# Wide attention: values projected first, two places of top-k ticks at a group's opening, inverse sums spread by transfers

**Profile.** One profiled execution on the slowest core, in us unless ns is written; L12 is line 12 of the kernel. 1 busy time (PEld: TensorE's weight loads), 2 busy tenths in 40 slices (PEclk: granted clock), 3 DMA queues, 4 the chain that ended last, 5 costly groups with the idle time before them and its releaser, 6 DMA issues. The chain is left out here.

```text
span 5789.3 us, 83299 instructions
## 1 busy us (share of the span) xinstructions
PE 4469.0 (77%) x30341; PEld 2878.0 (50%) x30341; DVE 4009.6 (69%) x8423; ACT 2738.6 (47%) x6039; POOL 1903.5 (33%) x1563
## 2 busy tenths in 40 slices
PE   4554578998677779999777678999777677999766
PEld 2333345666434455666533454666533453666334
DVE  6999957888786746888787646888787645223630
ACT  2444425766254533667345442666445351554333
POOL 2666612444322421444323430444243430000001
PEclk7566689999788889999888799999888798999888
DMA  3000001000311120000211130000131111000312
GB/s 127 12 12 26 1 22 25 19 13 15 59 18 66 43 98 22 16 19 15 53 18 57 51 105 22 13 13 13 29 52 36 64 42 44 11 11 13 61 67 70
DMA packets 113332, 213.58 MB, mean 37 GB/s; under 512 B 25728, under 2 KB 70632, under 8 KB 109552
## 3 DMA queue, kind: packets, MB, share of 16 engines
q1 hardware_dynamic: 104736, 190.94, 12.1%
q0 software_dynamic: 6144, 16.79, 0.9%
q10 hardware_dynamic: 2048, 0.53, 0.0%
HBM read 154.38 MB, written 49.73 MB: 35 GB/s over the span
## 5 line engine op out<-in xcount | busy, mean ns | idle before, releaser
L1536 DVE MAX8 vals<-work 128x8 f32<-128x128 f32 (+7 forms) x1536 | 1082.7, 746 | 0.2
L1926 POOL TENSOR_SCALAR keep<-ssb,vals 128x128 bf16<-128x128 f32 (+7 forms) x512 | 875.1, 1721 | 0.0
L1553 DVE MATCH_REPLACE8 work<-vals,work 128x128 f32<-128x128 f32 (+7 forms) x1024 | 752.2, 742 | 0.0
L480 PE MATMUL ring<-ident,pr 128*128 128x128 f32 x2031 | 431.7, 334 | 400.0 <-POOL pr L1931 363.3
L1913 POOL TENSOR_TENSOR pool_step<-ones 128x2 f32<-128x2 f32 x256 | 49.6, 194 | 2045.1 <-DVE vals L1536 2042.6
L585 PE MATMUL pA<-SC 128*128 128x512 f32 (+3 forms) x1536 | 616.0, 510 | 70.5 <-ACT SC L1219 34.1
L1931 POOL TENSOR_TENSOR pr<-keep,pr 128x128 f32<-128x128 bf16 (+7 forms) x512 | 647.6, 1285 | 0.0
L1536 DVE MAX8 vals<-ssb 128x8 f32<-128x128 f32 (+7 forms) x512 | 361.0, 746 | 297.0 <-ACT ssb L1146 296.7
L480 PEld LDWEIGHTS ring<-ident,pr 128*128 128x128 f32 x2031 | 296.8, 171 | 532.9 <-POOL pr L1931 388.7
L1685 DVE TENSOR_REDUCE nmax<-pA 128x1 f32<-128x512 f32 (+7 forms) x512 | 384.3, 751 | 251.9 <-PE pA L586 251.5
L1158 ACT ACTIVATE prT<-ring 128x512 f32<-128x512 f32 (+1 forms) x675 | 336.2, 500 | 359.0 <-PE ring L480 357.9
(11 more groups left out here) (262 smaller groups left out, 8568.3 us busy)
## 6 DMA issues: line engine op xcount, KB each, us to landing
SC<-in_w SPq DMA_DIRECT2D x64, 512.0 KB, 7.1
stage<-parts SPq DMA_DIRECT2D x384, 64.0 KB, 2.4
parts<-SC SPq DMA_DIRECT2D x72, 256.0 KB, 2.8
SC<-parts SPq DMA_DIRECT2D x144, 128.0 KB, 7.7
SC<-in_wqkv SPq DMA_DIRECT2D x32, 384.0 KB, 2.9
rows_out<-SC SPq DMA_DIRECT2D x92, 128.0 KB, 1.7
SC<-rows_in SPq DMA_DIRECT2D x20, 512.0 KB, 3.9
SC<-in_ffn_we SPq DMA_DIRECT2D x4, 2048.0 KB, 10.2
```

What stands on the lines that cost most here:

```text
L480: mm = pe.transpose(r[:, blk % 4 * P:blk % 4 * P + P], pr0[:, p % 2, blk * P:blk * P + P], ident[:, :])
L1536: m = v.max(vals0[:, y, i, 8 * n:8 * n + 8], src[:, lo:hi])
L1553: done[i] = cht.mark(v.match_replace(out=work0[:, lo:hi], in_to_replace=vals0[:, y, i, 8 * n:8 * n + 8], in_values=src[:, lo:hi], imm_valu ...
L1926: pool.tensor_scalar(keep0[:, lo:hi], ssb0[:, p % 2, lo:hi], vals0[:, p % 2, i, TOPK - 1:TOPK], None, ALU.is_ge).then_inc(s["k"], 1)
```

**Old kernel.**

- median of three runs: 5786.15 us
- profiled execution: 5791.26 us, span 5789.3 us
- TensorE matmul busy: 4469.0 us (77%)
- VectorE busy: 4009.6 us (69%)
- ScalarE busy: 2738.6 us (47%)
- GpSimd busy: 1903.5 us (33%)
- wide attention beside ticks, first sequence: 901 to 1449 us of the span
- wide attention of the last sequence, without ticks: to about 5349 us of the span

**Task.**

```python
def _L1_attn_ref(x, W_qkv, b_qkv, W_out, b_out):
    qkv = x @ W_qkv + b_qkv
    qkv = qkv.reshape(B, S, 3 * NUM_HEADS, HEAD_SIZE)
    Q = qkv[:, :, :NUM_HEADS, :]
    K = qkv[:, :, NUM_HEADS:2 * NUM_HEADS, :]
    V = qkv[:, :, 2 * NUM_HEADS:, :]
    scores = jnp.einsum('bqhi,bkhi->bhqk', Q, K) / jnp.sqrt(jnp.float32(HEAD_SIZE))
    mask = jnp.triu(jnp.full((S, S), -10000.0, dtype=scores.dtype), k=1)
    probs = jax.nn.softmax(scores + mask, axis=-1)
    vals = jnp.einsum('bkhi,bhqk->bqhi', V, probs)
    vals = vals.reshape(B, S, NUM_HEADS * HEAD_SIZE)
    return vals @ W_out + b_out
```

**Modification.**

- TensorE projects the values first, into `pA[1]`, as soon as the exponential of unit 14 has released it; then the queries into `pA[0]`, the last values of the group before, ticks, the keys into `pA[1]` (once VectorE has taken the values out), ticks again, and the scores.
- `vs` has two buffers. VectorE draws ticks at the first place, takes the reciprocal, moves the values out, and draws ticks at the second place ahead of the first row maximum.
- A group's opening has two places of weight 3.5 in 23, for one of weight 4 in 20; the stage has the same ticks in all.
- For all groups but a sequence's last, the inverse sums go to DRAM and come back spread over the partitions by transfers of the SP queue, in place of TensorE's matmuls and ScalarE's two copies. The row sums are stored in another order for that, and GpSimd normalises at unit 3 in place of the opening.

```diff
@@ -71,8 +71,8 @@
         return self.ORDER[u // 2], u % 2
-    def unit_of(self, i, j):
-        return self.ORDER.index(i) * 2 + j
+    def column(self, u):
+        return u % 2 * NT + self.ORDER[u // 2]
     def chunks(self, u):
@@ -138,14 +138,14 @@
-    STAGES = (("wide", 8 * 17, 0.51), ("prep", 12, 0.04), ("flip", 8 + 48, 0.22), ("route", 6, 0.04),
+    STAGES = (("wide", 8 * 18, 0.51), ("prep", 12, 0.04), ("flip", 8 + 48, 0.22), ("route", 6, 0.04),
               ("moe", 23, 0.19))
...
         for name, points, share in self.STAGES:
-            weight = [4 if name == "wide" and i % 17 == 0 else 1 for i in range(points)]
+            weight = [3.5 if name == "wide" and i % 18 < 2 else 1 for i in range(points)]
             if name == "prep":
@@ -318,7 +319,7 @@
         kT = cut(6144, N)
         Z_half = cut(4096, N).rearrange("p (t d) -> p t d", d=D)
-        vs = cut(7168, N).rearrange("p (t d) -> p t d", d=P)
+        vs = [cut(lo, N).rearrange("p (t d) -> p t d", d=P) for lo in (10240, 7168)]
         pr = cut(11776, 2048).rearrange("p (a n) -> p a n", n=N)
         zcols = Z[:, :, :].rearrange("p t d -> p (t d)")
@@ -375,7 +376,7 @@
         t0 = {k: sem(f"t0_{k}") for k in ("st0", "st1", "mx", "e", "th", "vw", "k", "p", "sd", "ri", "nm", "wo", "y", "x")}
         f0 = {k: sem(f"f0_{k}") for k in ("w", "lg", "le", "nm", "se", "g", "y", "yb", "yc", "x")}
-        a1 = {k: sem(f"a1_{k}") for k in ("w", "bs", "pj", "eqk", "ev", "s", "mx", "e", "ri", "nm", "wo", "y", "x")}
+        a1 = {k: sem(f"a1_{k}") for k in ("w", "bs", "pj", "eqk", "ev", "s", "mx", "e", "ri", "nm", "wo", "y", "x", "iw", "rb")}
         a2 = {k: sem(f"a2_{k}") for k in ("d0", "st1", "st2", "st3", "on", "sm", "mt", "mh", "mf", "md", "pv", "o", "sd", "ri", "bc",
                                           "wo", "y", "x")}
@@ -602,7 +603,7 @@
                         for u in (2 * p, 2 * p + 1):
                             rows = slice(u % 2 * 64, u % 2 * 64 + 64)
-                            mm = pe.matmul(r[rows, 0:P], vs[:, kb, rows], prT[:, u % 4, kb * P:kb * P + P],
+                            mm = pe.matmul(r[rows, 0:P], vs[G % 2][:, kb, rows], prT[:, u % 4, kb * P:kb * P + P],
                                            start=(kb == 0), stop=(kb == i))
                     mm.then_inc(s_rf, 1)
@@ -612,9 +613,9 @@
                         for i in range(4 * half, 4 * half + 4):
                             for j in range(2):
-                                u = WD.unit_of(i, j)
+                                col = j * NT + i
                                 mm = pe.matmul(r[64 * j:64 * j + 64, i % 4 * P:i % 4 * P + P],
-                                               rinv[:, G % 2, u:u + 1].to_broadcast([P, 64]), ident[:, :],
+                                               rinv[:, G % 2, col:col + 1].to_broadcast([P, 64]), ident[:, :],
                                                start=True, stop=True)
                         mm.then_inc(s_rf, 1)
@@ -622,27 +623,29 @@
                     G = b * 8 + g
                     if G:
+                        pe.wait_ge(s["e"], G * 16 - 1)
+                    pe.wait_ge(s["w"], (G + 1) * 48)
+                    for t in range(NT):
+                        for k in range(KC):
+                            mm = pe.matmul(pA[1][:, t * P:t * P + P], hT[:, k, t * P:t * P + P],
+                                           wq[:, k, 2 * P:3 * P], start=(k == 0), stop=(k == KC - 1))
+                    mm.then_inc(s["pj"], 1)
+                    if G:
                         pe.wait_ge(s["e"], G * 16)
-                    pe.wait_ge(s["w"], (G + 1) * 48)
                     for w in range(2):
+                        if w:
+                            if g:
+                                values(G - 1, 7)
+                            at("wide", g * 18)
+                            pe.wait_ge(s["ev"], G + 1)
                         for h in range(2):
                             for k in range(KC):
...
                                                hT[:, k, h * 512:h * 512 + 512], start=(k == 0), stop=(k == KC - 1))
                         mm.then_inc(s["pj"], 1)
-                    if g:
-                        values(G - 1, 7)
-                        spread(G - 1)
-                    at("wide", g * 17)
-                    pe.wait_ge(s["eqk"], G * 3 + 2)
-                    for t in range(NT):
-                        for k in range(KC):
-                            mm = pe.matmul(pA[0][:, t * P:t * P + P], hT[:, k, t * P:t * P + P],
-                                           wq[:, k, 2 * P:3 * P], start=(k == 0), stop=(k == KC - 1))
-                    mm.then_inc(s["pj"], 1)
+                    at("wide", g * 18 + 1)
                     pe.wait_ge(s["eqk"], G * 3 + 3)
                     scores(G, 0)
-                    pe.wait_ge(s["ev"], G + 1)
                     scores(G, 1)
                     for u in range(16):
@@ -965,16 +968,33 @@
             def wide(b, at):
+
+                def inverse_sums(G):
+                    n = G - b
+                    sp.wait_ge(a1["ri"], G + 1)
+                    sp.dma_start(inv_dram[G % 2].rearrange("j (i q) -> q (j i)", q=P), rinv[:, G % 2, :],
+                                 allow_slow_non_contiguous=True)\
+                      .then_inc(a1["iw"], 16)
+                    sp.wait_ge(a1["iw"], (n + 1) * 16)
+                    if G:
+                        sp.wait_ge(a1["nm"], G)
+                    for j in range(2):
+                        sp.dma_start(rbc[64 * j:64 * j + 64, :], inv_dram[G % 2, j].partition_broadcast(64))\
+                          .then_inc(a1["rb"], 16)
+
                 for g in range(8):
                     G = b * 8 + g
-                    at("wide", g * 17)
+                    at("wide", g * 18)
+                    if g:
+                        inverse_sums(G - 1)
+                    at("wide", g * 18 + 1)
                     if g + 1 < 8:
                         sp.wait_ge(a1["pj"], G * 3 + 3)
...
                         group_weights(g + 1)
                     for u in range(16):
-                        at("wide", g * 17 + 1 + u)
+                        at("wide", g * 18 + 2 + u)
             def flip(b, at):
@@ -1218,7 +1239,7 @@
                     act.activation(pr[:, u % 2, 0:w], pA[(u + 1) % 2][:, 0:w], ACT.Exp,
                                    bias=nmax[:, u % 4:u % 4 + 1],
-                                   accum_out=rsum[:, G % 2, u:u + 1]).then_inc(s["e"], 1)
+                                   accum_out=rsum[:, G % 2, WD.column(u):WD.column(u) + 1]).then_inc(s["e"], 1)
                 def turned(G, u):
@@ -1233,17 +1254,17 @@
                     act.mul(bq_s[:, :], bqk_sb[:, 0:1], 0.125).then_inc(s["bs"], 1)
                     act.wait_ge(s["bs"], G + 1)
-                    act.wait_ge(s["pj"], G * 3 + 1)
+                    act.wait_ge(s["pj"], G * 3 + 2)
                     for j in range(2):
                         rows = slice(j * 64, j * 64 + 64)
                         act.activation(qm[rows, j, :], pA[0][rows, :], ACT.Identity, scale=0.125,
                                        bias=bq_s[rows, :]).then_inc(s["eqk"], 1)
-                    act.wait_ge(s["pj"], G * 3 + 2)
-                    act.activation(kT, pA[1][:, :], ACT.Identity, bias=bqk_sb[:, 1:2]).then_inc(s["eqk"], 1)
                     if g:
                         out_of_psum(G - 1, 7)
-                        inverse(G - 1)
-                    at("wide", g * 17)
+                    at("wide", g * 18)
+                    act.wait_ge(s["pj"], G * 3 + 3)
+                    act.activation(kT, pA[1][:, :], ACT.Identity, bias=bqk_sb[:, 1:2]).then_inc(s["eqk"], 1)
+                    at("wide", g * 18 + 1)
                     exponential(G, 0)
                     for u in range(16):
@@ -1687,23 +1708,26 @@
                 def inverse(G):
                     v.wait_ge(s["e"], G * 16 + 16)
+                    if G >= 2:
+                        v.wait_ge(s["iw"], (G - 1 - (G - 1) // 8) * 16)
                     v.reciprocal(rinv[:, G % 2, :], rsum[:, G % 2, :]).then_inc(s["ri"], 1)
                 for g in range(8):
                     G = b * 8 + g
+                    at("wide", g * 18)
                     if g:
                         inverse(G - 1)
-                    at("wide", g * 17)
                     v.wait_ge(s["w"], (G + 1) * 48)
-                    v.wait_ge(s["pj"], G * 3 + 3)
-                    v.tensor_tensor(vs[:, :, :], pA[0][:, :].rearrange("p (t n) -> p t n", n=P),
+                    v.wait_ge(s["pj"], G * 3 + 1)
+                    v.tensor_tensor(vs[G % 2][:, :, :], pA[1][:, :].rearrange("p (t n) -> p t n", n=P),
                                     bv_bc[:, :].unsqueeze(1).to_broadcast([P, NT, P]), ALU.add).then_inc(s["ev"], 1)
+                    at("wide", g * 18 + 1)
                     rowmax(G, 0)
                     rowmax(G, 1)
...
```

(19 more changed lines are left out.)

**Estimate beforehand.** Bound by TensorE's order of work, with holes where engines wait for each other. 28 us for each of three sequences (84) plus 16 made 100 us, less 15 for coupling, 85: 5700 us, between 5640 and 5755.

**After the run.** The edit cost 1.6% of the run time.

The changed kernel takes 5880.43 us (median of four runs, 5877.67 to 5883.72) against 5787.99 us for the kernel before: a ratio of 1.0156 with a 95% interval of 1.0142 to 1.0171, so it is slower by 1.6%, 92 us. The profiled execution spans 5875.9 us.

A forecast was written before the change was run, and what follows sets the result against it.

The forecast's parts named there:

- holes: Wide stage beside ticks, mostly at openings: TensorE's 52 us of waits, some 15 us filled in each of three sequences.
- coupling: New order at the openings: keys wait for VectorE to move values out, ScalarE's ticks wait behind keys; 15 us taken off.
- spread of the inverse sums: TensorE's 1.92 us per group leaves it in 7 groups of 8, saving 13 us for a sequence.
- strongest way to a loss: Chain from VectorE's ticks to scores stalls TensorE, transfers delay ticks' data: 4 us at 28 openings, 5844 us; slower 0.08.
- last sequence: Without ticks, 18 us of holes and 13 us of spread allow at most 31 us; 16 us taken.

**Why the prediction was wrong.**

The prediction was 5700 us, between 5640 and 5755, faster with a chance of 0.87. Measured were 5880 us: outside the range, and the other way. Two steps failed: the holes that more ticks were to fill, and the price of the tighter coupling.

**The main cause** is the gate that the new order puts on VectorE. The values are projected into the PSUM tile that the keys need next, and VectorE, which works in the order written, moves them out only behind its first place of ticks. In the first wide stage TensorE waits 17.6 us for that move, and the projections of queries and keys take 69.25 us of TensorE where they take 57.74 us when the move comes first: five of the eight projections of keys run partly at 1.2 GHz behind the wait, in 5.4 to 6.5 us for 3.6. With VectorE's move alone put ahead of the ticks the kernel took 5816 us for 5880, and the stage 558.3 us for 580.9. With as many ticks at an opening as before the change it took 5785 us when they were split evenly over both places, 5810 us when all stood behind the move, and 5889 us when all stood ahead of it. In one opening of the changed kernel the values were ready at 1113.3 us, and the move started at 1123.6, behind the ticks. The Trainium skill says, in "TensorE: Matmul & The Clock Gate", section "Architectural detail: the array is 16× 32×32, not 1× 128×128", that VectorE's queue is strictly first in, first out. By that rule a move written behind ticks cannot pass them, and the trace agrees.

The gate is the largest part of the loss, not all of it. Four kernels, each one step on from the one before, give the parts: the kernel before with only the spread done by transfers, 5746 us; with more ticks at the opening as well, 5802 us; with the new order and its two places in place of the one, but the move ahead of the ticks, 5816 us; with the move behind the first ticks, which is the changed kernel, 5880 us. So 56 us belong to the number of ticks, 14 us to the rest of the new order, and 64 us to the gate.

**The spread of the inverse sums, taken as 13 us a sequence: held in the main.** TensorE's 1.92 us for each of 28 groups make 54 us; done alone, this part brought 46 us, 11 us a sequence (5746 us for 5792). The scattered transfers held up nothing that cost more than the 8 us between the two.

**The holes, of which 15 us a sequence were to be filled: the failing premise.** The prediction read VectorE's idle time at the openings (36.6 and 30.1 us) as time that more ticks could fill. The wait for the values did fall (to 9.7 us), but TensorE, busy 496 of 548 us, was the fuller engine, and ticks moved to the opening left holes elsewhere. They also need TensorE themselves, for their scores: of the 36.6 us, 17.0 us were one wait at the stage's first opening, where the changed kernel waits 9.7 us for the values and then 7.9 us for the scores of a tick. In the old order, with the spread by transfers, a weight of 7 in 23 for the opening's ticks in place of 4 in 20 cost 56 us (5802 for 5746): VectorE's wait for top-k scores rose from 24.8 to 48.0 us and the one for row-maximum input from 27.8 to 45.5 us. In the new order, the step from two places of weight 2 in 20 to two of 3.5 in 23 cost 95 us (5785 to 5880).

**The coupling, taken as 15 us in all: the term that was mis-sized.** The new order and the larger opening together cost 5880 − 5746 = 134 us on top of the transfers' gain. The prediction's own strongest way to a loss had named this chain, with 4 us lost at each of 28 openings and 5844 us in all. The chain was right and too small, and its other half, the transfers holding up their queue, did not show. Laid on the 21 openings with ticks and a group before them, the measured loss is some 6 us each. In the first stage, 581 us for 539 us with the transfers alone, TensorE's idle ahead of the keys is 17.6 us and the slower clock in the projections 11.5 us.

**The last sequence, forecast 16 us shorter, was 7 us shorter.** In the old order with transfers it was 13 us shorter (864.2 us from the first projection to the end, for 877.5), and 10 us (867.1) in the run with more ticks, which has none there either. So projecting the values first costs some 4 to 7 us even where no ticks stand beside it.

The new order costs time at the old number of ticks, too: with two places of weight 2 in 20 it took 5785 us, 39 us more than the old order with transfers. What these 39 us are made of was not tested, and the waits of the first stage (548.3 us for 538.6) explain only a part. TensorE's wait for exponentials is 16.5 us for 10.0, it waits 4.7 us for ScalarE's copy of the keys, which now come last, and in return its wait of 8.8 us for the values' move is gone; its busy time is 491 us for 486, at a mean granted clock of 0.97 for 0.98.

**What to carry to other kernels.**

Before filling an engine's idle time with other work, ask what stands behind that work on the same engine, and who waits for it: filler ahead of an instruction that frees a PSUM tile can cost the fuller engine more than it gives the idle one. Ask, too, whether the filler needs the engine that is being waited for; if it does, the hole only changes its name. Move a drain of PSUM ahead of filler, and size each portion to what the other engine really has to do meanwhile; here three ticks ahead of the drain made no wait, and four or five made one of 1.9 to 4.2 us, with a slower clock behind it, at 5 of 7 openings. When a change has several parts, the part that takes work off the fullest engine (here the spread) may be worth having alone: at 5746 us it is the fastest kernel of all that were measured.

**What the runs showed of the hardware.**

TensorE's clock fell around gaps of only 2 to 4 us, with shorter waits ahead of them; in the 15.8 us before the second of these lines (the gap is their end) TensorE was busy 10.28 us and still had a mean granted clock of 0.97. Two openings of the changed kernel:

```profile
1051.12 5.40 PE L643 MATMUL pA<-hT,SC 128*128 128x512 f32 x8 [1.86 <-DVE SC L1722]
...
1124.84 6.51 PE L643 MATMUL pA<-hT,SC 128*128 128x512 f32 x8 [4.17 <-DVE SC L1722]
```

The same eight matmuls take 3.60 us at full clock, so the halved clock added 1.8 to 2.9 us to each of five waits of 1.9 to 4.2 us in the first wide stage. The length of the gap alone does not tell it: with all of the opening's ticks ahead of the move, the keys took 5.40 us behind a gap of 0.92 us and 3.70 us behind one of 0.70 us. Behind the second line above the granted clock is 1.00 again (1131 to 1140 us, TensorE busy 7.08 us). The Trainium skill, "TensorE: Matmul & The Clock Gate", section "Part 1: The HAM clock gate", has the throttled state as the default and activity as what releases it. The fall and the return here agree with it.

The write of 128 x 16 inverse sums, transposed, into DRAM is slow by itself and cheap for the kernel: the SP queue's waits in the changed kernel show 11.1 us for each of 28,

```profile
SPq L982 <- DMA inverse_sums<-rinv: 311.5, 28, 12.0
```

and the packets of the run rise from 113332 to 175598, some 2220 for each group. Still the kernel before with this part alone is 46 us faster. In the changed kernel's first wide stage no wait of TensorE, VectorE or ScalarE is put down to a transfer, and GpSimd's product waits 11.4 us for these. The Trainium skill, "DMA: Bandwidth & Descriptors", section "Rules for kernel authors", states that a non-contiguous last dimension becomes one descriptor per element. By that rule the write would make 2048 descriptors a group, an estimate, and the trace agrees: its packets under 512 B rise from 25728 to 84416, 2096 for each of 28 groups.
